# Conv and projection biases folded into the matmuls, tanh and gating read from the bank, in a fused Mamba block

## The edit

The last row of the projection weights is subtracted from the other 127 (the features add up to zero) and its place is given to the bias; the last feature of `xlnT` is held at one. For the convolution the four taps are products of that matrix, and `conv_b` is added to the last row of the last tap. The bank then holds the finished value: ACT takes the tanh of it straight from the bank, one activation for each half, and DVE reads the bank again for (1 + tanh) * value. The factors 0.5 move into `xpw` and `opw`. The correction matmul for the first three tokens (`cw3`, `early`) goes, as do `hcb` and `hrb`. `sres` has three buffers in place of two. The places of all tasks are new. Cut to its core:

```diff
 S1 = (
-    dict(xlnp=-231, stats=-207, xlnT=-175, res0=-167, rh0=-159, xh0=-152, xh1=-148, rstd=-130, xc1=-125,
...
-    dict(stats=-89, xlnp=-85, xln=-83, xc0=-80, rstd=-56, xlnT=-56, res0=-46, xb=-31, xc1=-29, res1=-28,
-         xh0=-28, rh0=-27, xc=-27, proj=-25, xh1=-25, rh1=-24, sres=-24, pj=-23, dt0=-22, dt1=-22, bTp=-21,
-         c1=-20, exp=-20, soft=-20, sp0=-20, sp1=-20, bT=-17, delta=-11, ln=-10, uTp0=-9, uTp1=-2, uT0=1,
-         uT1=1),
...
+    dict(xlnp=-215, xc0=-193, stats=-191, xlnT=-190, xh0=-181, xc1=-163, xh1=-159, rstd=-149, xln=-149,
+         res0=-146, xb=-145, res1=-141, xm0=-138, rh0=-134, xm1=-129, rh1=-128, rm0=-121, proj=-109, rm1=-104,
+         dt1=-100, dt0=-95, pj=-95, bTp=-79, sp0=-75, relu0=-68, sp1=-68, uTp0=-68, relu1=-67, exp=-64, ln=-62,
+         bT=-60, c1=-60, delta=-57, soft=-57, uTp1=-55, uT0=-48, uT1=-35),
+    dict(xlnp=-192, xln=-148, xlnT=-143, res0=-127, rstd=-125, rh0=-122, xc0=-108, xc1=-107, rm0=-101, res1=-96,
+         xh0=-93, proj=-92, xm0=-92, xm1=-92, stats=-91, xb=-80, xh1=-79, rh1=-75, dt0=-72, pj=-72, dt1=-70,
+         rm1=-67, sp0=-62, sp1=-61, exp=-55, ln=-53, bTp=-51, uTp0=-46, bT=-44, relu0=-41, soft=-35, c1=-28,
+         relu1=-22, uT0=-18, uTp1=-13, uT1=-8, delta=-6),
+    dict(xlnp=-139, xln=-130, xc0=-116, xlnT=-109, xc1=-101, xb=-99, xh0=-87, xh1=-84, stats=-78, proj=-68,
+         pj=-65, dt0=-63, sp0=-59, sp1=-57, exp=-56, dt1=-55, xm0=-54, xm1=-54, bT=-50, bTp=-48, res1=-47,
+         ln=-46, rstd=-46, res0=-42, soft=-39, rh0=-37, rh1=-37, c1=-36, rm0=-35, delta=-33, rm1=-33, uTp0=-8,
+         uTp1=-8, uT0=-6, uT1=-4, relu0=12, relu1=21),
...
@@ the loads, on the queues of SP and ACT
-            sp.dma_start(cw3[:, :], conv_w[0:KC - 1, :]).then_inc(ld_cw, 16)
...
+            sp.dma_start(wlast[:, :], in_w[127:128, :].broadcast_to([128, 2 * DI])).then_inc(ld_win, 16)
+            sp.dma_start(cbb[96:128, :], conv_b.unsqueeze(0).broadcast_to([32, DI])).then_inc(ld_cw, 16)
...
-            act.dma_start(win[:, :], in_w).then_inc(ld_win, 16)
+            act.dma_start(win[0:112, :], in_w[0:112, :]).then_inc(ld_win, 16)
+            act.dma_start(win[112:127, :], in_w[112:127, :]).then_inc(ld_win, 16)
+            act.dma_start(win[127:128, :], in_b.unsqueeze(0)).then_inc(ld_win, 16)
@@ ACT, stage 1
-                        nc.scalar.activation(sca[:, h, t0:t1], plan["1", p, f"xc{h}"][:, 0:n], ACT.Identity, scale=0.5,
-                                             bias=hcb[:, h:h + 1]).then_inc(s_xh[h], 1)
-                        if h == H - 1:
...
-                            nc.scalar.activation(scd[:, :, t0:t1], sca[:, :, t0:t1], ACT.Tanh).then_inc(s_tx, 1)
...
+                        table_set("exp_and_others")
+                        nc.scalar.activation(xc[:, c % N_XC, h, t0:t1], plan["1", p, f"xc{h}"][:, 0:n], ACT.Tanh,
+                                             scale=0.5).then_inc(s_tx[h], 1)
...
-                        half, tanh = gate_scratch(c)
-                        nc.scalar.activation(half[:, h, t0:t1], plan["1", p, f"res{h}"][:, 0:n], ACT.Identity, scale=0.5,
-                                             bias=hrb[:, h:h + 1]).then_inc(s_rh[h], 1)
...
-                            nc.scalar.activation(tanh[:, :, t0:t1], half[:, :, t0:t1], ACT.Tanh).then_inc(s_tr, 1)
...
+                        table_set("exp_and_others")
+                        nc.scalar.activation(sres[:, c % N_SRES, h, t0:t1], plan["1", p, f"res{h}"][:, 0:n], ACT.Tanh,
+                                             scale=0.5).then_inc(s_tr[h], 1)
@@ DVE, setup
+            def setup_last_row():
+
+                dve.wait_ge(ld_win, N_LD_WIN)
+                nc.vector.tensor_tensor(win[0:127, :], win[0:127, :], wlast[0:127, :], ALU.subtract).then_inc(s_diff, 1)
...
+                last_row = wtap[96:128, KC - 1, :]
+                nc.vector.scalar_tensor_tensor(out=last_row, in0=cbb[96:128, :], scalar=ident[96:128, 127:128], in1=last_row,
+                                               op0=ALU.mult, op1=ALU.add).then_inc(s_wtap, 1)
@@ DVE, stage 1
-                    nc.vector.scalar_tensor_tensor(out=xc[:, c % N_XC, :, t0:t1], in0=scd[:, :, t0:t1], scalar=1.0,
-                                                   in1=sca[:, :, t0:t1], op0=ALU.add, op1=ALU.mult).then_inc(s_xc, 1)
...
+                        nc.vector.scalar_tensor_tensor(out=xc[:, c % N_XC, h, t0:t1], in0=xc[:, c % N_XC, h, t0:t1],
+                                                       scalar=1.0, in1=plan["1", p, f"xc{h}"][:, 0:n], op0=ALU.add,
+                                                       op1=ALU.mult).then_inc(s_xc[h], 1)
...
+                    if f"rm{h}" in now:
+                        dve.wait_ge(s_tr[h], p + 1)
+                        nc.vector.scalar_tensor_tensor(out=sres[:, c % N_SRES, h, t0:t1], in0=sres[:, c % N_SRES, h, t0:t1], scalar=1.0,
+                                                       in1=plan["1", p, f"res{h}"][:, 0:n], op0=ALU.add,
+                                                       op1=ALU.mult).then_inc(s_sres[h], 1)
@@ PE, stage 1
-                        bank = claim(plan["1", p, f"xc{h}"], (s_xh[h], p + 1))
+                        bank = claim(plan["1", p, f"xc{h}"], (s_xc[h], p + 1))
...
-                                nc.tensor.matmul(bank[:, 0:KC - 1], cw3[:, h * 128:(h + 1) * 128], early[:, :],
-                                                 start=False, stop=False)
...
-                        bank = claim(plan["1", p, f"res{h}"], (s_rh[h], p + 1))
+                        bank = claim(plan["1", p, f"res{h}"], (s_sres[h], p + 1))
```

More of the change, by code:

```diff
@@ new lines @@
+    dict(xln=-113, xb=-87, xlnT=-86, rstd=-74, xc0=-62, xlnp=-62, res0=-60, xc1=-54, xm0=-52, xh0=-50, rh0=-45,
+         xm1=-45, xh1=-44, rm0=-43, proj=-42, pj=-39, dt0=-38, dt1=-38, res1=-36, rh1=-34, sp0=-32, sp1=-32,
+         bTp=-29, c1=-27, rm1=-27, soft=-27, exp=-26, bT=-22, ln=-21, delta=-20, uTp0=-18, uT0=-13, uTp1=-4,
+         uT1=-3, relu0=7, stats=18, relu1=85),
+    dict(xb=-102, xln=-97, xlnp=-64, xlnT=-54, xc0=-52, xc1=-52, xm0=-52, xh0=-49, xh1=-47, xm1=-46, res0=-45,
+         proj=-42, rm0=-38, dt1=-37, pj=-36, rh0=-36, dt0=-34, res1=-32, sp1=-32, sp0=-30, c1=-29, soft=-29,
+         bTp=-28, exp=-28, rh1=-28, ln=-27, rm1=-26, bT=-25, delta=-22, uTp0=-8, uTp1=-4, uT0=-2, rstd=1, uT1=2,
+         relu0=4, stats=11, relu1=69),
@@ L116 @@
[L116 to L119, removed]
+    dict(yev=10, yg=10, yp=10, op=31, x1=35, rstd1=36, x1p=36, ffn1=38, rstd2=38, x1T=38, x2=39, xsp=44, gi0=46,
+         u0=48, xs=48, w0=49, k0=50, tgi0=50, xsT=50, k1=51, gi1=52, tk0=53, tk1=54, v0=54, tgi1=55, n0=56,
+         u1=57, v1=60, w1=60, base=62, go0=62, n1=62, rstd3=62, go1=63, yb0=63, yb1=63, x3=64, tgo0=65, tgo1=66,
+         wo=67, x3T=67, x3p=67, ffn2=68, x4=68),
@@ new lines @@
+    dict(yp=11, yg=12, yev=13, op=23, rstd1=27, x1=27, rstd2=31, x2=34, x1T=35, ffn1=36, x1p=36, w1=38, gi0=39,
+         gi1=39, k0=39, k1=39, n0=39, u0=39, u1=39, v0=39, w0=39, xs=39, xsT=39, xsp=39, tgi0=40, tgi1=40,
+         tk0=40, v1=40, go1=41, n1=41, tk1=41, tgo1=42, go0=43, yb1=43, yb0=44, base=45, wo=45, x3=45, tgo0=46,
+         x3p=47, ffn2=48, rstd3=49, x3T=52, x4=53),
+    dict(yev=9, yp=9, yg=10, op=12, rstd1=12, x1=12, x1p=13, ffn1=18, rstd2=18, x2=18, x1T=20, xsp=25, k1=26,
+         xs=27, gi0=28, xsT=28, gi1=29, u0=29, w0=30, tk1=31, k0=32, tgi1=32, tgi0=33, w1=34, tk0=35, u1=35,
+         base=38, v0=39, v1=39, n0=41, go0=42, tgo0=44, go1=45, tgo1=45, n1=46, yb0=48, yb1=49, rstd3=54, wo=54,
+         x3p=64, x3=72, x3T=77, ffn2=82, x4=93),
@@ new lines @@
+    dict(yev=8, yp=12, rstd1=15, yg=16, x1T=18, op=19, x1p=29, ffn1=33, x1=34, rstd2=45, xsT=45, x2=47, xsp=51,
+         base=54, xs=55, go0=56, tgo0=58, gi1=61, w0=63, gi0=64, k0=65, tgi1=66, w1=67, v0=69, tgi0=71, n0=76,
+         u0=76, v1=78, n1=80, u1=80, yb0=80, go1=84, k1=84, yb1=84, tk0=88, tk1=94, rstd3=96, tgo1=101, wo=115,
+         x3p=128, x3=147, x3T=160, ffn2=184, x4=201),
+    dict(yev=10, yp=13, yg=27, op=29, x1T=33, rstd1=40, x1=42, x1p=43, ffn1=48, x2=49, rstd2=51, base=55, xs=62,
+         xsp=67, xsT=78, gi1=84, w0=88, w1=90, v0=92, k0=94, gi0=98, tgi1=98, u0=98, v1=98, k1=99, rstd3=99,
+         n0=104, u1=104, n1=106, tgi0=109, go0=113, go1=113, tk0=114, wo=119, yb0=119, tgo0=127, tk1=127,
+         x3p=130, yb1=130, tgo1=152, x3=171, x3T=192, ffn2=198, x4=286),
@@ L169 @@
 WARM = dict(xlnp=24, xc=4, proj=2, op=0, xsp=34, wo=8)
-R_CW, R_CB, R_INX, R_INR, R_DTB, R_DSK, R_RMS, R_SPL, R_END = 0, 8, 10, 12, 14, 16, 18, 19, 20
+R_DTB, R_DSK, R_RMS, R_SPL, R_END = 0, 2, 4, 5, 6
+N_SRES = 3
+VECTOR_RELU = (0,)
 def build(nc, x, in_w, in_b, conv_w, conv_b, xp_w, xp_b, dt_w, dt_b, a_log, d_skip, op_w, op_b,
@@ L244, in build @@
         bxd = sb("bxd", [128, N_BXD, H, CT])
+        wlast = bxd[:, 0, 0, :]
+        cbb = bxd[:, 0, 1, 0:DI]
         dA = sb("dA", [128, N_DA, H, CT])
@@ L291, in build @@
```

(85 more changed lines are left out.)

110 lines of the change are left out of this document (24 added, 86 removed).

## The computation

```python
x = L0_attn_a_x                                      # (2, 1024, 128)
x = x + mamba(_layernorm(x))                         # the part that the change touches
x = x + _layernorm(x) @ sign(ffn_w).T
x = x + gated_scan(_layernorm(x))                    # 128 -> 256 -> 128, a scan over the tokens
x = x + _layernorm(x) @ sign(ffn_w).T

def mamba(x):
    xr = x @ in_proj_w + in_proj_b                   # 128 -> 512
    x_in, res = (xr[..., :256], xr[..., 256:])
    xp = jnp.pad(x_in, ((0, 0), (3, 0), (0, 0)))
    xc = conv_b + sum((xp[:, k:k + l, :] * conv_w[k] for k in range(4)))
    xc = jax.nn.silu(xc)
    d_raw, Bm, Cm = jnp.split(xc @ x_proj_w + x_proj_b, 3, axis=-1)   # 16 states each
    delta = jax.nn.softplus(d_raw @ dt_proj_w + dt_proj_b)
    dA = jnp.exp(delta[..., None] * -jnp.exp(A_log))
    dBx = (delta * xc)[..., None] * Bm[:, :, None, :]
    # for every token: h = dA * h + dBx;  y = sum over the 16 states of h * Cm
    return (y + xc * D_skip) * jax.nn.silu(res) @ out_proj_w + out_proj_b
```

## The kernel as it stood

| what | before |
| --- | --- |
| median of 2 runs | 328.91 us (327.32 to 330.5) |
| the profiled execution: its time / its span | 328.62 us / 326.9 us |
| mean granted PE clock | 0.94 |
| busy, whole span | PE 82%, DVE 84%, ACT 83%, POOL 78% |
| largest groups | POOL `hC` 177.1 us, ACT `bxT` 95.0 us, ACT `dA` 84.7 us, DVE scans 73.1 and 69.1 us |
| ACT table loads | 9, 11.5 us busy |

### One profiled run, no edit

How to read it: one execution, slowest core, us unless ns; L and a number is a source line. 1 busy time by engine, 2 the same in 40 slices (tenths; PEclk the granted TensorE clock), 3 DMA queues, 4 the chain that set the end, 5 groups by cost and what they waited for, 6 DMA issues and landing times. The chain is left out here.

```text
span 326.9 us, 5239 instructions
## 1 busy us (share of the span) xinstructions
PE 267.9 (82%) x1630; PEld 204.6 (63%) x1630; DVE 274.1 (84%) x433; ACT 269.8 (83%) x545; POOL 253.4 (78%) x231
## 2 busy tenths in 40 slices
PE   5979797595999788689899898568875896997984
PEld 4745354394967666565568695445555885766873
DVE  2746839679995899579999999869999999997796
ACT  1277999999999998999999989999999896643250
POOL 2432298899999798899959989999999997942532
PEclk9895879979799999589999999999998999999999
DMA  7405200304313201302103304103033023000002
GB/s 226 123 4 200 97 0 0 131 0 152 83 64 128 97 34 52 119 0 88 42 0 128 130 5 136 32 0 130 0 129 120 11 71 123 0 2 0 3 2 64
DMA packets 9487, 22.32 MB, mean 68 GB/s; under 512 B 1322, under 2 KB 6420, under 8 KB 7412
## 3 DMA queue, kind: packets, MB, share of 16 engines
q1 hardware_dynamic: 9172, 21.20, 18.8%
q10 hardware_dynamic: 288, 0.79, 0.7%
HBM read 20.68 MB, written 1.31 MB: 67 GB/s over the span
## 5 line engine op out<-in xcount | busy, mean ns | idle before, releaser
L586 POOL TENSOR_TENSOR hC<-hst,crep 128x512 f32<-128x512 f32 x124 | 177.1, 1461 | 18.2 <-DVE hst L1071 11.5
L786 ACT ACTIVATE bxT<-uT,bT 128x256 f32<-128x256 f32 x224 | 95.0, 498 | 0.0
L1101 PE MATMUL bx<-ident,bxT 128*128 128x128 f32 x480 | 70.6, 291 | 25.3 <-ACT bxT L786 17.4
L796 ACT ACTIVATE dA<-delta,aneg 128x512 f32<-128x512 f32 x128 | 84.7, 713 | 0.0
L1101 PEld LDWEIGHTS bx<-ident,bxT 128*128 128x128 f32 x480 | 57.5, 149 | 42.4 <-ACT bxT L786 25.3
L1071 DVE TENSOR_TENSOR_SCAN hst<-dA,hst,bx 128x512 f32<-128x512 f32 x60 | 73.1, 1262 | 10.8 <-ACT dA L796 8.2
L1071 DVE TENSOR_TENSOR_SCAN hst<-dA,bx 128x512 f32<-128x512 f32 x60 | 69.1, 1201 | 11.2 <-PE bx L1101 8.1
L1279 PE MATMUL yT<-ident,hC 128*128 128x128 f32 x512 | 69.4, 281 | 1.2 <-ACT ysb L737 1.1
L1279 PEld LDWEIGHTS yT<-ident,hC 128*128 128x128 f32 x512 | 61.2, 146 | 6.5 <-issue 4.0
L1205 PE MATMUL side<-xT,wkg 128*128 128x512 f32 (+1 forms) x64 | 28.1, 550 | 3.8 <-ACT xT L719 2.0
L475 POOL TENSOR_SCALAR ve<-mv 128x4 f32<-128x4 f32 (+1 forms) x19 | 4.3, 225 | 28.5 <-DVE mv L860 27.8
(11 more groups left out here) (182 smaller groups left out, 413.2 us busy)
## 6 DMA issues: line engine op xcount, KB each, us to landing
crep<-bc_scr SPq DMA_DIRECT2D x16, 1024.0 KB, 4.7
xt<-in_L_attn_a_x_dram SPq DMA_DIRECT2D x4, 256.0 KB, 3.6
brep<-bc_scr SPq DMA_DIRECT2D x4, 256.0 KB, 3.1
out_dram<-xt SPq DMA_DIRECT2D x3, 256.0 KB, 2.3
crep<-in_L_attn_a_conv_w_dram ACTq DMA_DIRECT2D x1, 512.0 KB
wkg<-in_L_attn_b_W_ugg_dram SPq DMA_DIRECT2D x1, 384.0 KB, 4.1
win<-_L_attn_a_in_proj_w_dram ACTq DMA_DIRECT2D x1, 256.0 KB, 3.4
out_dram<-xt SPq DMA_DIRECT2D x2, 128.0 KB, 1.8
```

The source lines that it names most:

```text
L586: nc.gpsimd.tensor_tensor(hC[:, s % N_HC, h], states(s)[:, h], crep[:, q % N_CREP, s % PER_CREP, :], ALU.mult).then_inc(hc_done, 1)
L786: last = nc.scalar.activation(bxT[:, t % N_BXT, j, :], uT[:, par, j, :], ACT.Copy, scale=bT[:, par, j, n:n + 1])
L796: nc.scalar.activation(dA[:, s % N_DA, h, :], delta[:, par, h, :], ACT.Exp, scale=aneg[:, h, n:n + 1]).then_inc(dA_done, 1)
L1101: last = nc.tensor.transpose(bank[:, j * 128:(j + 1) * 128], src[:, j, :], ident[:, :])
```

## Expected

The prediction took ACT to bound the kernel while scans run, with POOL close behind. From 328.9 us it took 5.5 in the loop and 2.5 in the start, giving 320.9; it predicted 321 us, 313 to 329 in 8 of 10 cases.

## On the chip

The edit cost 2.2% of the run time.

| what | changed kernel |
| --- | --- |
| median of 11 runs | 338.16 us (333.88 to 339.69) |
| before, median of 10 runs beside and ahead of them | 330.91 us (327.32 to 334.06) |
| ratio to before | 1.022, 95% interval 1.017 to 1.0269: it takes longer; whether by over 2% is not settled |
| the profiled execution: its time / its span | 339.58 us / 337.8 us |

The account below looks back on a forecast made before the run.

Parts of the forecast that it names:

- ACT as the engine that bounds the loop, POOL behind it: While scans run: of 30 us ACT is busy 29.2 and 29.3, POOL 29.7 and 29.1, DVE only 25.4.
- the work that the prediction took off ACT: Chunks 1 to 3: evictions of 2.7 us go, tanh takes 2.4 us for 2.1; about 2.5 us a chunk, 7.4 in all.
- 5.5 of the 7.4 us would come out of the time: Loop, chunks 1 to 3: not all that ACT sheds can come out, as POOL is as full; 5.5 us taken.
- POOL's work unchanged and as full as ACT's: While scans run: the change takes no work from POOL, busy 29.7 and 29.1 of 30 us, which limits the gain.
- DVE no slower when it reads the bank: DVE keeps the same number of elements, half of them now read from the bank, and should be no slower.
- 2.5 us off in the start: Ahead of the first scan, at 38.9 us before: evictions and correction matmuls go, subtraction, added row and loads come; 2.5 us less.
- Two to four more table loads: Start, ACT's new order of tanh, `exp` and `ln` in chunks 0 and 1: added loads of 1.28 us each, some fitting ACT's room.
- The tail changed only in its order: Tail: not touched but for its order, so no term in the sum.
- The strongest way to the other side: Loads delay the first scan and held banks stall PE in the loop, giving back all ACT sheds: 330 us; no own chance.
- The chances: Whole kernel: 0.57 for faster by over 2%, 0.35 for within 2%, 0.08 for slower by over 2%.

## Afterwards

### Why the prediction was wrong

The prediction was 321 us, with 313 to 329 as its range; the kernel takes 338.16 us, 2.2% more than before (interval 1.7% to 2.7%).

The main cause: in the changed kernel stage 2 is put off, and its chains then hold ACT in the steps. ACT is idle 10.1 us more in the steps of chunk 2 (12.3 us for 2.2), nearly all of them in one chain at their end, where the last of chunk 0's stage 2 meets the first of chunk 1's. Chunk 3's steps are 6.9 us longer by the work put off until then. The late first scan adds 5.7 us of ACT's idle time in the start. Against these 15.8 us stand 3.7 us less work for ACT and 1.2 us less idle time elsewhere, and 10.9 us is what the traces differ by (the medians by 7.3). The runs that show it for stage 2: its new places alone, put into the kernel before, took it to 360.9 us, and in the folded kernel with stage 1 where it was they cost 9.1 us (353.6 to 362.7 us). It was not tried in the changed kernel itself.

Why there are new places at all: DVE now reads the convolution's and the gate's bank a second time, so each bank stays taken until DVE, whose list is full of scans, has been there. With the biases folded and all else as before the kernel took 327.4 us, 0.5% less than before, so the folding itself is free. With the bank read added, chunk 0's stage 1 at its new places and all the rest at those of before it took 353.6 us, and PE stood 11.1 us for a bank in the steps of chunks 1 and 2. With a copy by ACT that frees the bank, and 7.4 us more ACT work, it took 340.9: the held bank costs 12.7 us at those places, net of the copies. The changed kernel takes 15.4 us less than the 353.6, and in its steps only one such wait is left, of 3.4 us. So its new places answer most of the held bank, and what they cost in its stead is more than the 3.7 us that ACT was spared.

Point by point:

- ACT as the engine that bounds the loop, POOL behind it: so the busy times say, and the work that the prediction took off ACT did go. It said 7.4 us over chunks 1 to 3. In the kernel with the four added table loads taken out again ACT is busy 260.8 us for 269.8 before, 9.0 less, chunk 0 included.
- That 5.5 of the 7.4 us would come out of the time: the step that failed. It took the time from the busy share of the fullest engine, gave the new places of stage 2 no term, though all places were new, and left out who frees a bank. All of ACT's saving and more went into waits: ACT's idle time rose from 57.1 to 71.7 us (span less busy), 10.1 us of the rise in chunk 2's steps.
- POOL's work unchanged and as full as ACT's: its number of products was the same, 124, but each took 1355 ns in the mean for 1461, and POOL was busy 241.2 us for 253.4. It did not bind here; what made its products shorter was not tested.
- DVE no slower when it reads the bank: right, and of no help. DVE's busy time fell from 274.1 to 269.9 us.
- 2.5 us off in the start: wrong in sign and size. The first scan moved from 38.9 to 61.6 us. With the biases folded and nothing else it came at 40.6, and with the bank read added and only chunk 0's stage 1 at new places at 43.6, so in neither was there anything off. The table of places said where the 22.7 us would come from, ACT having 17.0 us more to do ahead of the first scan: the `xm`, `proj`, `exp` and `delta` of chunk 1 have places under zero in the whole count, and the prediction read them only for table loads.
- Two to four more table loads: four came. Without them the first scan is 6.4 us earlier in the profiled execution; by the medians of separate comparisons (338.2 and 333.2 us) 4.9, which their intervals don't separate. The Trainium skill, "ScalarE: Activation LUTs", section "What ACT_TABLE_LOAD costs", has a load at about 1283 ns whatever the set; the trace agrees, with 1283 ns for the 13 loads here. Behind the three loads between 32.8 and 38.0 us the next activation began within 0.02 us, so a load cost its own length there.
- The tail changed only in its order: right, 37.6 to 36.4 us.
- The strongest way to the other side, table loads on the chain to the first scan and banks held until DVE has read them, at 330 us: both mechanisms are real, the loads with 6.4 us of the first scan and the held bank with 12.7 us at the old places, but neither is the main loss of the changed kernel, in whose steps PE waited 3.4 us for a held bank. The loss by the places of stage 2 was not named. The chances were 0.35 for within 2% and 0.08 for slower by over 2%, and the interval (1.7% to 2.7%) does not settle which of the two came.

What is open: most of the 12.0 us in the start and in chunk 0's steps of the kernel with the bank given back early, over those of before. And it was not tried what the changed kernel does with stage 2 at its old places and chunk 1's stage 1 at its new ones, which would show by itself how much of the loss is stage 2's.

### What to carry to other kernels

When a second engine is to read a PSUM bank in place of an SBUF copy, price the bank, not the eviction: the bank is free only when the slowest list comes to its read, and here, at unchanged places, four saved evictions of 0.68 us cost more than they gave: with the bank freed by a copy instead, the steps of chunk 1 were 4.2 and those of chunk 2 6.9 us shorter. Take that from the trace before the change: the distance between the eviction and the later operation that will now do the freeing, beside how soon the same bank is claimed again. And where a change comes with a new order of lists, give the order a term of its own: read which work crosses the first and the last step of each loop, and where two chains over several engines come to stand side by side. Here this moved more time than the operations saved.

### What the runs showed of the hardware

One DVE operation of 128x512, both inputs in SBUF, took 5.88 us in the changed kernel where its median is 0.69, beside twelve POOL products on end:

```profile
196.03 14.92 POOL L578 TENSOR_TENSOR hC<-hst,crep 128x512 f32<-128x512 f32 x12
...
205.61 5.88 DVE L998 SCALAR_TENSOR_TENSOR tgi<-kb,tgi 128x512 f32<-128x512 f32 x1
```

It ends at 211.5 us, half a microsecond behind the end of POOL's row. A product of that row took 1.24 us, so DVE stood through about four of them (an estimate from these rows). The gating can be compared at the same places. In the folded kernel with the places of before, a half of 128x512 read from the bank took at most 0.67 us; in the one where DVE reads ACT's copy in SBUF, two inputs in SBUF, up to 1.81. The Trainium skill, "SBUF — State Buffer", section "SBUF: two separate sides", has DVE with two SBUF inputs and a POOL operation that reads SBUF share one port pair, which the one that starts first holds for its whole instruction while the other is blocked. By that rule an operation with one of its inputs in PSUM has nothing to wait for. The trace agrees in both cases, with 5.88 us and up to 1.81 for two inputs in SBUF and at most 0.67 for one; here the gain on DVE was real and was spent on the bank.

A wait of PE was followed by the lower of TensorE's two clock levels. In the folded kernel with the places of before, PE stood 4.7 us for a bank; the granted clock behind it was 0.50 (1.2 GHz) and four matmuls took 3.65 us. With the bank given back by a copy there was no wait, and the same four took 1.92 us at 1.00 (2.4 GHz). In the changed kernel eight small ones took 2.08 us at 0.50 behind its 3.4 us wait, and 1.13 us at 234.8 us of the same trace.
